# Cross-attention experts and an FP4 feed-forward block: weights laid out transposed by the host, down projection with tokens on the output's partitions

### Which function is being tuned?

```python
# x: (1024 tokens, 256); ctx: (4 experts, 256, 256), used as Wg, Wu and Wd of every expert
h = layernorm(x)
for e in range(4):                       # expert by token id
    y = (silu(h @ ctx[e].T) * (h @ ctx[e].T)) @ ctx[e].T
    out = where(expert_ids == e, y, out)
x = x + out
h = layernorm(x)
# 4-bit codes, two to an int32 (low first), one scale per 32 inputs
Wg, Wu, Wd = (LUT[codes] * scales for gate, up, down)   # (2048, 256), (2048, 256), (256, 2048)
x = x + (gelu_tanh(h @ Wg.T) * (h @ Wu.T)) @ Wd.T
```

### Which lines change?

The host passes context, packed codes and scales with their inner dimension on the partitions; features are reordered, even ones first, since two codes share a word, and each scale is written out for the 16 packed words that it serves. The eight groups now hold 768 columns: 256 of gate, 256 of up, 256 of down. One group is decoded by one set of four VectorE operations of 768 columns instead of five of 512 and five of 256, dequantised by three GpSimd operations, split by one ScalarE and one VectorE operation of 1,536 columns, all in SBUF. The factor 64 that was put into the scales moves to the gelu's input scale and to the last residual sum. The down projection has the product as stationary and the weights as moving operand (four token blocks by three matmuls of 256 columns instead of six of 512), so tokens lie on the output's partitions. Transposes of context, weights and output leave TensorE; those of h stay. Loops become unrolled. The first down item of the second chunk waits for the residual sum of the first.

```diff
+DECODE_AT = {5: 0, 8: 1, 14: 2}
+DEQUANT_AT = {6: (0, 0), 7: (0, 1), 8: (0, 2), 12: (1, 0), 13: (1, 1), 14: (1, 2)}
+W_HI_AT = {10: 0, 15: 1}
+W_LO_AT = {11: 0}
...
+            ctx_v = ctx_t.rearrange("(k p) c -> p k c", p=P)
...
+                sp.dma_start(ctx_rows[:, :, cols], ctx_v[:, :, cols]).then_inc(s_ctx[half], 16)
...
+            for g in range(G):
+                if g >= 2:
+                    sp.wait_ge(nib_step, 3 * (g - 2) + 1)
+                sp.dma_start(w_pk[:, g % 2, :], codes_v[:, g, :]).then_inc(s_pk[g % 2], 16)
+                if g >= 2:
+                    sp.wait_ge(w_nat_ok, 3 * (g - 1))
+                sp.dma_start(w_sc[:, g % 2, :], scales_v[:, g, :]).then_inc(s_sc[g % 2], 16)
...
-            def dequant_gu(g):
-                pool.wait_ge(gu_codes, g + 1)
-                for m in range(2):
-                    nc.gpsimd.tensor_tensor(
-                        gu_nat[:, m, :, :].rearrange("p i (b c) -> p (i b) c", c=BLOCK),
-                        gu_code[:, 256 * m:256 * (m + 1)].bitcast(fp8).rearrange("p (b c) -> p b c", c=BLOCK),
-                        gu_sc[:, m, g, :].unsqueeze(2).to_broadcast([P, 16, BLOCK]),
-                        ALU.mult).then_inc(gu_nat_ok, 1)
-            def dequant_d(g):
-                pool.wait_ge(d_codes, g + 1)
+            def dequant(g, m):
+                if m == 0:
+                    pool.wait_ge(codes_ok, g + 1)
+                    pool.wait_ge(s_sc[g % 2], 16 * (g // 2 + 1))
+                    if g > 0:
+                        pool.wait_ge(w_lo_ok, g)
+                cols = slice(256 * m, 256 * (m + 1))
                 nc.gpsimd.tensor_tensor(
-                    d_nat[:, :, :, :].rearrange("p h i q -> p h q i"),
-                    d_code[:, :].bitcast(fp8).rearrange("p (h q i) -> p h q i", h=KT, i=2),
-                    d_scx[:, :, :].unsqueeze(3).to_broadcast([P, KT, P, 2]),
-                    ALU.mult).then_inc(d_nat_ok, 1)
-            def lo_inter(n, u):
+                    w_nat[:, :, cols],
+                    code[:, g % 2, cols].bitcast(fp8).rearrange("p (c k) -> p k c", k=2),
+                    w_sc[:, g % 2, cols].unsqueeze(1).to_broadcast([P, 2, 256]),
+                    ALU.mult).then_inc(w_nat_ok, 1)
...
+            for n in range(EI):
                 masked(n)
-                if n in DECODE_AT:
-                    dequant_gu(DECODE_AT[n])
+                if n in DEQUANT_AT:
+                    dequant(*DEQUANT_AT[n])
                 if n in (3, 11):
                     inv_std(n // QI + 1)
-            dequant_d(0)
             for t in range(NPAIR):
-                if t < LATE:
-                    dequant_gu(t + EARLY)
-                lo_inter(2 * t, 0)
-                if t + 1 < NPAIR:
-                    dequant_d(t + 1)
-                lo_inter(2 * t + 1, 1)
+                if t + 2 < G:
+                    for m in range(3):
+                        dequant(t + 2, m)
+                lo_inter(2 * t)
+                lo_inter(2 * t + 1)
                 if t == 1:
                     inv_std(3)
-            with pool.Fori(NPAIR, 2 * NPAIR - 1) as t:
-                for u in range(2):
-                    lo_inter(2 * t + u, u)
-            lo_inter(2 * NT - 2, 0)
+            for n in range(NT, 2 * NT - 1):
+                lo_inter(n)
...
-            def transpose_gu(g, m, piece):
-                psum = gu_bank(m, piece)
-                if piece:
-                    pe.wait_ge(w_lo_ok, piece - 1 if psum is ps_h else piece)
-                pe.wait_ge(gu_nat_ok, 2 * g + m + 1)
-                for kt in range(KT):
-                    for i in range(2):
-                        c = (2 * kt + i) * P
-                        mm = nc.tensor.transpose(psum[:, c:c + P], gu_nat[:, m, i, kt * P:(kt + 1) * P],
-                                                 ident[:, :])
-                mm.then_inc(w_ps, 1)
...
             def gate_up(n):
-                c, i = n // NT, n % NT
+                c, g, i = n // NT, n % NT // 2, n % 2
+                if c == 0 and i == 0:
+                    pe.wait_ge(w_lo_ok, g + 1)
                 for m, (psum, ready) in enumerate(((ps_gate, gate_ready), (ps_up, up_ready))):
+                    cols = slice(m * 256 + i * P, m * 256 + (i + 1) * P)
                     products(psum[n % 2][:, :],
-                             [(wgu_hi[:, m, kt, i * P:(i + 1) * P], wgu_lo[:, m, kt, i * P:(i + 1) * P],
+                             [(w_hi[:, g, kt, cols], w_lo[:, g, kt, cols],
                                hT_hi[:, kt, chunk_cols[c]], hT_lo[:, kt, chunk_cols[c]]) for kt in range(KT)]
                              ).then_inc(ready, 1)
             def down(n):
-                i, u = n % NT, 1 - n % 2
-                w = [slice(i * D + hb * P, i * D + (hb + 1) * P) for hb in range(KT)]
+                c, g, i, b = n // NT, n % NT // 2, n % 2, 1 - n % 2
+                first, last = n % NT == 0, n % NT == NT - 1
+                moving_hi, moving_lo = w_hi[:, g, i, 512:768], w_lo[:, g, i, 512:768]
                 pe.wait_ge(i_hi_ok, n + 1)
-                for hb in range(KT):
-                    nc.tensor.matmul(ps_o[hb][:, :], wd_hi[:, w[hb]], prod_hi[:, u, :], start=i == 0, stop=False)
-                    nc.tensor.matmul(ps_o[hb][:, :], wd_lo[:, w[hb]], prod_hi[:, u, :], start=False, stop=False)
+                for j in range(CT):
+                    tokens = slice(j * P, (j + 1) * P)
+                    fresh = first and (c == 1 or j % 2 == 0)
+                    nc.tensor.matmul(out_part(c, j), prod_hi[:, b, tokens], moving_hi, start=fresh, stop=False,
+                                     skip_group_check=True)
+                    nc.tensor.matmul(out_part(c, j), prod_hi[:, b, tokens], moving_lo, start=False, stop=False,
+                                     skip_group_check=True)
                 pe.wait_ge(i_lo_ok, n + 1)
-                for hb in range(KT):
-                    mm = nc.tensor.matmul(ps_o[hb][:, :], wd_hi[:, w[hb]], prod_lo[:, u, :], start=False,
-                                          stop=i == NT - 1)
-                    if i == NT - 1:
+                for j in range(CT):
+                    mm = nc.tensor.matmul(out_part(c, j), prod_lo[:, b, j * P:(j + 1) * P], moving_hi,
+                                          start=False, stop=last, skip_group_check=True)
+                    if last:
                         mm.then_inc(o_ready, 1)
...
+                for h in range(2):
                     pe.wait_ge(i_hi_ok, 2 * NT + h)
...
+                    for j in (2 * h, 2 * h + 1):
+                        tokens = slice(j * P, (j + 1) * P)
+                        nc.tensor.matmul(out_part(1, j), prod_hi[:, 0, tokens], moving_hi, start=False, stop=False,
+                                         skip_group_check=True)
+                        nc.tensor.matmul(out_part(1, j), prod_hi[:, 0, tokens], moving_lo, start=False, stop=False,
+                                         skip_group_check=True)
+                for h in range(2):
+                    pe.wait_ge(last_lo_ok, h + 1)
+                    for j in (2 * h, 2 * h + 1):
+                        nc.tensor.matmul(out_part(1, j), prod_lo[:, 0, j * P:(j + 1) * P], moving_hi,
+                                         start=False, stop=True, skip_group_check=True).then_inc(o_ready, 1)
...
+            for n in range(NT):
+                gate_up(n)
+                if n > 0:
+                    down(n - 1)
+                if n == 0:
                     pe.wait_ge(x1_ready, 4)
-                if t == NPAIR - 1:
+                if n == NT - 2:
                     transpose_h(6, ps_h)
-                    pe.wait_ge(w_lo_ok, piece_d(t) + 1)
-                    transpose_h(7, ps_w)
-                gate_up(2 * t + 1)
-                if t < LATE:
-                    transpose_gu(t + EARLY, 0, piece_gu_late(t, 0))
-                else:
-                    pe.wait_ge(w_lo_ok, piece_d(t) + 1)
-                down(2 * t)
-                if t < LATE:
-                    transpose_gu(t + EARLY, 1, piece_gu_late(t, 1))
+                    transpose_h(7, ps_g)
...
+            def hi_w(g):
+                act.wait_ge(w_nat_ok, 3 * (g + 1))
+                hi_part(w_hi[:, g, :, :], w_nat[:, :, :]).then_inc(w_hi_ok, 1)
+            def gelu(n):
+                u = n % 2
                 act.wait_ge(gate_ready, n + 1)
-                nc.scalar.activation(act_sb[:, u, :], ps_gate[u][:, :],
-                                     ACT.Gelu_apprx_tanh).then_inc(gelu_ready, 1)
-            def hi_inter(n, u):
+                nc.scalar.activation(act_sb[:, u, :], ps_gate[u][:, :], ACT.Gelu_apprx_tanh,
+                                     scale=FP4_SHIFT).then_inc(gelu_ready, 1)
...
+            for t in range(NPAIR):
+                gelu(2 * t)
+                hi_inter(2 * t)
+                if t + 2 < G:
+                    hi_w(t + 2)
```

(149 more changed lines are left out.)

330 lines of the change are left out of this document (73 added, 257 removed).

### What did one profiled run look like?

How to read it: one execution, slowest core, us unless ns; L and a number is a source line. 1 busy time by engine, 2 the same in 40 slices (tenths; PEclk the granted TensorE clock), 3 DMA queues, 4 the chain that set the end, 5 groups by cost and what they waited for, 6 DMA issues and landing times.

```text
span 213.8 us, 2940 instructions
## 1 busy us (share of the span) xinstructions
PE 204.4 (96%) x1046; PEld 167.5 (78%) x1046; DVE 131.7 (62%) x254; ACT 85.1 (40%) x148; POOL 98.5 (46%) x88
## 2 busy tenths in 40 slices
PE   7799999999999999999899999999999999999991
PEld 2578787999988887877788888888888888888871
DVE  2939997799979898989898964424112112111223
ACT  2485564525644434434344443524232332322320
POOL 6235748467643746755565754223332332242220
PEclk9999999999999999999999999999999999999999
DMA  5970001400000000000000000000200000000002
GB/s 160 374 289 3 0 2 12 187 0 0 2 3 0 2 0 3 0 2 0 0 0 3 0 0 0 3 0 0 98 0 3 0 0 0 0 3 0 0 0 98
DMA packets 4668, 6.66 MB, mean 31 GB/s; under 512 B 552, under 2 KB 3888, under 8 KB 4656
## 3 DMA queue, kind: packets, MB, share of 16 engines
q1 hardware_dynamic: 4656, 6.49, 8.8%
HBM read 5.44 MB, written 1.05 MB: 30 GB/s over the span
## 4 chain that ended last, share of the span: by engine, by line
PE 55%; DVE 34%; issue 3%; ACT 3%; POOL 2%; DMA 1%; ACTq 0%; DVEq 0%; POOLq 0%
PE bank L333 34%; PE bank L436 5%; PE bank L432 5%; PE bank L433 5%; DVE prod_lo L676 5%; DVE code_lh L730 4%; DVE h_sb L698 4%; DVE code_hi L728 3%; DVE stats L684 3%; DVE prod L710 2%; DVE prod L820 2%; PE bank L363 1%; DMA x_sb<-in_x 1%; DVE wgu_lo L676 1%; DVE x_sb L719 1%
## 5 line engine op out<-in xcount | busy, mean ns | idle before, releaser
L289 POOL TENSOR_TENSOR prod_lo<-prod,prod_hi 128x512 fp32r<-128x512 f32 x31 | 41.0, 1324 | 53.0 <-ACT prod_hi L552 52.4
L820 DVE TENSOR_TENSOR prod<-act_sb,bank 128x512 f32<-128x512 f32 x31 | 21.2, 685 | 54.9 <-PE bank L333 54.9
L333 PE MATMUL bank<-hT_hi,wgu_hi 128*128 128x512 f32 x128 | 50.7, 396 | 0.0
L333 PE MATMUL bank<-hT_hi,wgu_lo 128*128 128x512 f32 x128 | 50.0, 390 | 0.0
L333 PE MATMUL bank<-hT_lo,wgu_hi 128*128 128x512 f32 x128 | 49.9, 390 | 0.0
L552 ACT ACTIVATE prod_hi<-prod 128x512 fp32r<-128x512 f32 (+1 forms) x44 | 27.3, 623 | 56.1 <-DVE prod L820 46.9
L584 ACT ACTIVATE act_sb<-bank 128x512 f32<-128x512 f32 x32 | 19.0, 595 | 27.0 <-PE bank L333 26.9
L333 PEld LDWEIGHTS bank<-hT_hi,wgu_lo 128*128 128x128 f32 x128 | 24.0, 188 | 5.2
L333 PEld LDWEIGHTS bank<-hT_hi,wgu_hi 128*128 128x128 f32 x128 | 24.0, 188 | 4.8
L333 PEld LDWEIGHTS bank<-hT_lo,wgu_hi 128*128 128x128 f32 x128 | 24.1, 188 | 4.7
L273 POOL TENSOR_TENSOR gu_nat<-gu_code,gu_sc 128x512 f32<-128x512 fp8e4 x16 | 16.5, 1050 | 19.9 <-DVE gu_code L735 19.9
(11 more groups left out here) (96 smaller groups left out, 332.4 us busy)
## 6 DMA issues: line engine op xcount, KB each, us to landing
ctx_sb<-in_ctx SPq DMA_DIRECT2D x2, 512.0 KB, 4.9
gu_pk<-in_L_ffn_gate_W_packed SPq DMA_DIRECT2D x2, 512.0 KB, 6.8
gu_pk<-in_L_ffn_up_W_packed SPq DMA_DIRECT2D x2, 512.0 KB, 7.4
d_pk<-in_L_ffn_down_W_packed SPq DMA_DIRECT2D x1, 1024.0 KB, 4.8
out_x<-x_sb SPq DMA_DIRECT2D x3, 256.0 KB, 2.2
x_sb<-in_x SPq DMA_DIRECT2D x2, 256.0 KB, 3.0
x_sb<-in_x SPq DMA_DIRECT2D x1, 512.0 KB, 6.7
out_x<-x_sb SPq DMA_DIRECT2D x2, 128.0 KB, 2.1
```

Source lines behind the costliest of these rows:

```text
L289: nc.gpsimd.tensor_tensor(prod_lo[:, 1 - u, :], prod_sb[1 - u][:, :], prod_hi[:, 1 - u, :].bitcast(fp32), ALU.subtract).then_inc(i_lo_ok, 1)
L333: mm = nc.tensor.matmul(psum, w, m, start=first and n == 0, stop=last and n == 3 * len(terms) - 1, skip_group_check=True)
L820: tt(prod_sb[1 - u][:, :], act_sb[:, u, :], ps_up[u][:, :], ALU.mult).then_inc(inter_ready, 1)
```

### What were the times without the change?

| | |
|---|---|
| median of 3 runs | 217.68 us (217.23 to 217.9) |
| profiled execution: span | 213.8 us |
| busy: TensorE, VectorE, ScalarE, GpSimd | 96%, 62%, 40%, 46% |
| chain that ended last | TensorE 55%, VectorE 34%, ScalarE 3%, GpSimd 2% |
| HBM read, written | 5.44 MB, 1.05 MB |

### Did it help?

The edit cost 8.4% of the run time.

The changed kernel takes 234.88 us (median of 4 runs, 233.44 to 236.64) against 217.63 us for the kernel before in the same comparison: 8.4% slower, ratio 1.084, 95% interval 1.077 to 1.091. The prediction was 208.7 us, faster. The four runs lie in two pairs, 233.44 and 233.47 us, 236.29 and 236.64 us; the profiled execution is the one of 233.47 us (span 231.7 us).

What follows compares the result with a forecast made beforehand. Bounds: TensorE in the second feed-forward half, TensorE and VectorE in the first, mostly VectorE in the expert part. Terms -8 + 2.5 - 0.9 - 1.3 - 1.3 = -9.0 gave 208.7 us, range 204.5 to 213.

Steps and rivals of the forecast that it cites:

- Removing the transposes gives TensorE time back: First feed-forward half: 20 groups of four transposes leave, 0.44 us of TensorE each, so 8.8 us; after stalls, -8 us.
- Less than the 8.2 us that TensorE needs: First feed-forward half: VectorE's decoding, two products and one wide subtraction per pair take less than TensorE's 8.2 us.
- 3.7 us for stalls: First feed-forward half: allowance because decoding precedes each pair's first product and GpSimd dequantises before making the low part.
- Contention: Subtraction and decoding on SBUF run two to three times slower beside GpSimd; pairs wait over 2 us; 219 us; slower 0.04.
- The expert part: Six groups of transposes leave, but VectorE's load there stays nearly as it was: -1.3 us.
- The small terms: Down projection as 12 matmuls of 256 columns, +2.5 us; last sum sooner after the last product, -1.3 us.
- Twelve matmuls of 256 columns for the down projection: Down projection: 1.44 us against 1.36 for six of 512, 0.08 times 31 items, +2.5 us.
- The end: Kernel's end: a copy and transposes leave, last sum 1.3 us after the last product instead of 2.6, -1.3 us.
- the terms there: After the first half: down matmuls +0.08 us per item, transposes of the first output half leaving -0.9, the end -1.3.

### Why was the prediction wrong?

**The main cause.** The change leaves VectorE's work per pair as long as it was and puts the preparation of weights into the path of the products, ahead of them. In the first feed-forward half one ring sets the pace: VectorE subtracts and decodes (6.4 to 7.5 us), then forms the first product of a pair; ScalarE takes its high part, then the wide high part of the next weights (1.4 us), and only then the second gelu, for which the second product and behind it the next subtraction wait. The first four pairs take 11.4 to 12.6 us where TensorE needs 8.4. With the first product put ahead of the decoding and the second gelu ahead of the wide high part, and no work left out, the kernel took 225.8 us instead of 234.9, and the stretch fell from 79.7 to 69.8 us, against 70.2 before the change. So the order made the loss of this half. That there was no gain either comes, most likely, from VectorE's operations waiting for GpSimd: with the dequantisation narrowed to 8 columns and the order kept, the two mask operations took 0.36 us instead of 1.2 and 1.3, the stretch 66.4 us and the kernel 218.2 us (an upper bound, since GpSimd's own work is gone too).

**Removing the transposes gives TensorE time back: right, and worth nothing where it was claimed.** 20 groups of 0.44 us did leave the first half. But TensorE was not what the half waited for after the change; it was busy 6.5 to 8.9 tenths of the time up to 141 us.

**"Less than the 8.2 us that TensorE needs": the step that failed.** The prediction summed VectorE's work of a pair (2.6 us of decoding, 1.4 for two products, 1.6 to 3 for one subtraction, so 5.6 to 7.0), found it smaller than TensorE's time, and left 3.7 us for stalls in the whole half, for a gain of 8. Both parts of the step were wrong. The sum: VectorE was busy 9.55 to 9.9 us in each of the first three pairs and 8.7 in the fourth, about as long as before the change (9.3 to 9.8, and 8.4). The decoding took 4.8 to 4.9 us from its first operation to the product behind it, 5.9 in the fourth pair, and statistics and normalisation, 1.0 to 2.35 us in each of the first three, were not in the sum. The overlap: VectorE stood still for another 2.7 us of each pair. Time per pair was set by a chain through engines that work in order, and the prediction looked for the order in VectorE and GpSimd and not in ScalarE, where the second gelu stands behind the wide high part. Taking that one operation out of the ring, alone, brought the stretch to 72.9 us; putting the decoding behind the product, alone, to 72.7. The half lost 9.5 us instead of gaining 8.

**Contention: named as the rival, priced as unlikely.** The prediction named decoding on SBUF operands slowed two to three times by GpSimd as the strongest way to the other side, priced it at 219 us and gave everything slower than before a chance of 0.04; its own sum had 2.6 us, which fits the lengths without GpSimd (measured at 29 us: 0.36 and 0.35 us for the two masks, 0.56 for the last). In the first half the masks took 1.22 and 1.32 us each. Such operations were slow before the change too: the two strided ones on the down codes took 1.3 and 1.4 us on average in that half, against 0.39 and 0.66 in the expert part with GpSimd idle. What the change added are the low parts: they had been taken out of PSUM, and such an operation kept its 0.69 us whatever GpSimd did; the changed kernel takes them from SBUF, where the one of 1,536 columns took 1.75 us alone and 2.77 when it started inside a GpSimd operation. The Trainium skill, page "SBUF — State Buffer", section "Who interferes with whom", says that a VectorE operation with two SBUF inputs contends with a GpSimd operation that reads SBUF, that one in a two-port mode contends with GpSimd as well, and that whichever issues first holds the shared ports for the whole instruction. The traces agree: products reading PSUM take 0.68 to 0.69 us with GpSimd idle or busy, while even an operation of 16 columns took 1.1 us when it started inside a GpSimd operation.

**The expert part: forecast -1.3 us, measured +9.1.** The prediction said that VectorE's load would stay nearly as it was. It led the part before, so every microsecond counted: its decoding and low parts of weights went from 9.8 to 14.0 us, with a third group decoded inside the part and the nibble operation at 1.9 us beside GpSimd instead of 0.9. With this work cut to 16 columns, 5.3 of the 9.1 us came back; with GpSimd's dequantisation narrowed instead, 3.8 us between the third and the last gated product. Of the rest, the trace shows 1.5 us in the normalisation and 0.9 in the low part of the context, both on SBUF beside GpSimd, and 1.9 us behind the last gated product, where TensorE's granted clock was 0.50 from 66 to 70 us and 0.70 from there to 74.6. These were read from the two traces and not tried one by one.

**The small terms were about right.** Twelve matmuls of 256 columns for the down projection: forecast +0.08 us per item, measured 4.18 - 4.08 = +0.10. The end: forecast that the last sum ends 1.3 us after the last product instead of 2.6, measured about 1.4. From the end of the first half on the kernel gained 0.8 us; the forecast for the terms there (16 items at +0.08, -0.9, -1.3) sums to 0.9.

**Clock.** It was granted at its lower level (0.50, 1.2 GHz) in four stretches, about 66 to 73, 83 to 86, 97 to 100 and 121 to 124 us; TensorE stood still for 2.1 to 4.1 us before each of them (the first fell within such a pause); no fall followed its pause of 1.8 us before 107.1 us. In the kernel before it was 1.00 all through. So this follows from the waits. In the expert part it fell on the path (the 1.9 us above); in the first half VectorE, which set the pace, did not wait for TensorE. Apart from that, some executions start at half clock. The likely reason is that the transposes of the context no longer fill TensorE's pause: with four more warm-up products the kernel with both orders changed took 223.2 us instead of 225.8.

### What carries over to other kernels?

When transposes are removed from the busiest engine, ask which engine the data passes now and from which memory: a low part read out of PSUM cost 0.69 us whatever GpSimd did, the same subtraction and the decoding in SBUF cost their length plus a wait of up to 1 us for each GpSimd operation that they met, so the number of operations matters and not only their width. Add up everything that the engine does in a round, statistics and normalisation too, with lengths read beside the engine that will run next to it. A comparison of busy time per round with the round of the busiest engine is not enough: follow the products of one round through every in-order engine and add up what stands in front of them. In this kernel the wide merged operations belonged behind the latency-critical ones: moving them there gave back 9.9 us.

### What did the runs show of the hardware?

- A decoding operation, subtraction or normalisation of VectorE on SBUF that starts inside a mask, dequantisation or low-part operation of GpSimd ends only after that one has ended, whatever its width (so it was in 261 of 262 such starts in the eight profiles): 16 columns took 1.14 us, 768 columns 1.22; back to back dequantisations and decoding operations take turns, and both get longer (GpSimd 1.05 to 1.4 us). The other way round GpSimd waits: its low part took 2.08 us instead of 1.29 when it started inside VectorE's wide subtraction (122.94 us).
- The statistics of the normalisation, also read from SBUF, did not wait: two took 0.74 us inside a GpSimd mask operation (22.24 us) and 0.74 with GpSimd idle (97.10 us).
- In the changed kernels TensorE pauses after the warm-up for 1.2 to 2.6 us, until its first transposes at 6.8 to 7.9 us, and this can go either way: in one profile (pause 1.65 us) products of 512 columns came every 0.23 us from 9.1 us on, in others (1.2 to 2.6 us) every 0.43 us, up to 12 us in one and up to 18 or 19 in four. With a pause of 0.2 us (14 warm-up products) they came every 0.23 us in the one profile there is.
- Two products of 256 columns are not worth one of 512: 0.12 us against 0.23 us looks equal, but the six pairs of a down projection cost 0.1 us more, over 31 items 3 us. The end of the changed kernel, where they can be counted:

```profile
226.31 0.28 PE L347 MATMUL bank<-w_hi,prod_hi 128*128 128x256 f32 x1
...
227.27 0.64 PE L354 MATMUL bank<-w_hi,prod_lo 128*128 128x256 f32 x4
...
227.59 1.41 DVE L628 SCALAR_TENSOR_TENSOR x_sb<-bank,x_sb 128x256 f32<-128x256 f32 x4 [0.78 <-PE bank L354]
```
